# Layer 0's weight splits ahead of the expert choice, the second duo's input behind the gates

**Profile.** How to read it: one execution, slowest core, us unless ns; L and a number is a source line. 1 busy time by engine, 2 the same in 40 slices (tenths; PEclk the granted TensorE clock), 3 DMA queues, 4 the chain that set the end, 5 groups by cost and what they waited for, 6 DMA issues and landing times.

```text
span 633.0 us, 10021 instructions
## 1 busy us (share of the span) xinstructions
PE 622.3 (98%) x3912; PEld 562.8 (89%) x3912; DVE 409.1 (65%) x628; ACT 330.0 (52%) x430; POOL 6.0 (1%) x15
## 2 busy tenths in 40 slices
PE   8999999999999999999999999999999999999996
PEld 6978888888888888899999999999999999999996
DVE  4672422232143454998878979979969979969752
ACT  5341121121112443786686677776766766866551
POOL 1200000000000000000000000000000000000000
PEclk9999999999999999999999999999999999999999
DMA  7722292243216874997875776785786776565311
GB/s 282 319 67 100 76 353 71 67 168 131 68 66 200 296 230 172 370 374 249 310 241 208 299 236 209 301 245 202 298 239 225 295 236 220 177 225 205 129 68 67
DMA packets 49809, 131.25 MB, mean 207 GB/s; under 512 B 5730, under 2 KB 23138, under 8 KB 48738
## 3 DMA queue, kind: packets, MB, share of 16 engines
q1 hardware_dynamic: 45442, 122.75, 55.7%
q10 hardware_dynamic: 4320, 7.87, 3.3%
HBM read 105.43 MB, written 25.17 MB: 206 GB/s over the span
## 4 chain that ended last, share of the span: by engine, by line
PE 94%; DMA 3%; ACT 1%; DVE 1%; SPq 1%; issue 0%; POOL 0%; ACTq 0%
PE sums L339 94%; DMA in<-x 1%; DMA w_raw<-in_w 1%; DVE w_lo L692 0%; ACT w_hi L533 0%; SPq L207 0%; PE sums L429 0%; DVE in L698 0%; ACT stage L616 0%; SPq L219 0%; POOL w_raw L332 0%; ACT in L541 0%; DVE x_stage L767 0%; ACT x_stage L561 0%; ACT gatedT_hi L554 0%
## 5 line engine op out<-in xcount | busy, mean ns | idle before, releaser
L339 PE MATMUL sums<-in,hi_ring 128*128 128x256 f32 (+1 forms) x1536 | 261.5, 319 | 0.8 <-DMA in<-x 0.8
L339 PEld LDWEIGHTS sums<-in,hi_ring 128*128 128x128 f32 x1536 | 219.9, 191 | 17.7 <-DMA in<-x 1.0
L793 DVE TENSOR_TENSOR lo_ring<-raw,hi_ring 128x1024 fp32r<-128x1024 f32 x128 | 156.1, 1220 | 21.7 <-ACT hi_ring L582 21.1
L582 ACT ACTIVATE hi_ring<-raw 128x1024 fp32r<-128x1024 f32 x128 | 134.7, 1053 | 28.5 <-DVE raw L781 20.2
L339 PE MATMUL sums<-in,lo_ring 128*128 128x256 f32 x1024 | 143.3, 283 | 0.0
L339 PEld LDWEIGHTS sums<-in,lo_ring 128*128 128x128 f32 x1024 | 135.9, 191 | 5.0
L339 PE MATMUL sums<-in,w_hi 128*128 128x512 f32 x512 | 136.4, 398 | 1.5 <-ACT in L541 0.7
L339 PEld LDWEIGHTS sums<-in,w_hi 128*128 128x128 f32 x512 | 92.9, 188 | 19.6 <-issue 1.4
L781 DVE TENSOR_TENSOR raw<-raw,w_full 128x1024 f32<-128x1024 f32 x64 | 78.1, 1220 | 26.0 <-ACT raw L571 25.7
L767 DVE TENSOR_TENSOR x_stage<-sums,x_stage 128x512 fp32r<-128x512 f32 x32 | 22.1, 691 | 112.4 <-ACT x_stage L561 112.4
L561 ACT ACTIVATE x_stage<-sums 128x512 fp32r<-128x512 f32 x32 | 19.1, 597 | 136.2 <-PE sums L339 132.9
(11 more groups left out here) (76 smaller groups left out, 272.1 us busy)
## 6 DMA issues: line engine op xcount, KB each, us to landing
raw<-in_mask SPq DMA_DIRECT2D x64, 512.0 KB, 4.5
raw<-in_w SPq DMA_DIRECT2D x64, 512.0 KB, 3.9
x<-x_stage SPq DMA_DIRECT2D x64, 256.0 KB, 2.7
in<-x SPq DMA_DIRECT2D x8, 2048.0 KB, 8.7
raw_x<-in_x SPq DMA_DIRECT2D x16, 512.0 KB, 6.9
out<-stage ACTq DMA_DIRECT2D x30, 256.0 KB, 4.2
w_raw<-in_w SPq DMA_DIRECT2D x8, 512.0 KB, 12.2
w_full<-in_w SPq DMA_DIRECT2D x8, 512.0 KB, 4.6
```

The lines of the kernel that those rows point to most:

```text
L339: mm = pe.matmul(o, w, v, start=first and n == 0, stop=last and n == len(parts) - 1, skip_group_check=True)
L582: act.activation(hi_ring[:, q % RING, :, :], raw[:, q % RAW_RING, :, :], ACT.Copy).then_inc(hi_ready, 1)
L793: dve.tensor_tensor(lo_ring[:, q % RING, :, :].rearrange(flat), raw[:, q % RAW_RING, :, :].rearrange(flat), hi_ring[:, q % RING, :, :].bit ...
```

**Old kernel.**

| | before |
|---|---|
| time, median of 3 | 634.37 us |
| the profiled execution | 634.76 us, span 633.0 us |
| TensorE matmul busy | 622.3 us, 98% |
| VectorE busy | 409.1 us, 65% |
| ScalarE busy | 330.0 us, 52% |
| GpSimd busy | 6.0 us, 1% |
| TensorE's share of the chain that ended last | 94% |
| TensorE busy, 42 to 60 us | 16.68 of 18 us |
| TensorE busy, 60 to 250 us | 190.00 of 190 us |
| granted TensorE clock over the span | 0.998 |

**Reference program.**

```python
logits = einsum('btd,ed->bte', x, Wr) + 5.0 * one_hot(language_ids)
topw, topi = top_k(logits, 2)
gates = sum(one_hot(topi) * softmax(topw), axis=-2)
h = einsum('btd,erd->bter', x, A)
x = x + einsum('btd,od->bto', x, W) + 2.0 * einsum('bter,bte,eor->bto', h, gates, B)
# layer 1: x + x @ (W1.T) + b + coeff[b] * (x @ (2*mask[b] - 1))
# layer 2: x + x @ weight[ids[b]].T        layer 3: x + 2 * A3[ids[b]] @ (B3[ids[b]] @ x)
```

**Modification.** All of layer 0's weight tiles 4 to 7 are split directly behind b0, ahead of `copy_down` and `gap_exp` on ScalarE and ahead of `choose` and `gate` on VectorE. The four splits of the second duo's input, which stood behind the first four evictions of duo 0, now stand two on each side of `split_gated(0)`. At the start of the tile stream, `sign` and `finish` of tile 8 come ahead of the split of tile 7 and no longer behind it. No load is moved.

```diff
@@ ScalarE: def split_tile(q) @@
-                if OT < q + 1 < len(TILES):
+                if OT <= q + 1 < len(TILES):
                     sign(q + 1)
@@ ScalarE: order of calls @@
             act.activation(b0_hi[:, :], b0_raw[:, :], ACT.Copy).then_inc(b0_hi_ready, 1)
-            split_w0(4)
+            for i in range(4, OT):
+                split_w0(i)
             copy_down(0)
             gap_exp(0)
-            split_w0(5)
+            split_x(1, 0)
+            split_x(1, 1)
             split_gated(0)
-            split_w0(6)
-            split_w0(7)
+            split_x(1, 2)
+            split_x(1, 3)
             for n in range(DUOS):
                 for i in range(OT):
                     evacuate0(n, i)
                     if n + 1 < DUOS:
-                        if i < QUARTERS:
+                        if n > 0 and i < QUARTERS:
                             split_x(n + 1, i)
...
-            sign(OT)
             for q in range(OT, len(TILES)):
@@ VectorE: order of calls @@
+            for i in range(4, OT):
+                split_w0(i)
             choose(0)
-            split_w0(4)
             gate(0)
-            split_w0(5)
+            split_x(1, 0)
+            split_x(1, 1)
             split_gated(0)
-            split_w0(6)
-            split_w0(7)
+            split_x(1, 2)
+            split_x(1, 3)
             for n in range(DUOS):
                 for i in range(OT):
                     evacuate0(n, i)
                     if n + 1 < DUOS:
-                        if i < QUARTERS:
+                        if n > 0 and i < QUARTERS:
                             split_x(n + 1, i)
...
-            finish(OT)
             for q in range(OT, len(TILES)):
```

**Effect.** About level: a run takes 0.16% less time than it did.

The changed kernel takes 633.04 us (median; 631.78 to 634.71) against 634.11 us before, measured beside it: a ratio of 0.9984 with a 95% interval of 0.9978 to 0.9990, that is 1.07 us faster by the medians, 0.6 to 1.4 us by the interval. It lies at the median of its kernel, whereas the profiled execution of the kernel before, 634.76 us, lay 0.65 us above its own; so the 1.7 us between the two spans must not be read as the gain.

What follows compares the result with a forecast made beforehand. TensorE, busy 98% of the span, was taken to bound the kernel; closing its 1.32 us wait, plus a few tenths of matmul pacing, less a tenth or two at the eviction, gave 1.4 us: 633.0 us, range 632.2 to 634.3 us.

Steps and rivals of the forecast that it cites:

- TensorE bounds the kernel, and a closed gap passes to the end: Whole kernel: TensorE is busy 98% of the span and runs without waits to 200 us, so nothing behind returns the gain.
- The size of the gap: TensorE before the second duo's first down product: 1.32 us wait closes, plus few tenths pacing, less a tenth or two: 1.4 us.
- Faster by more than 0.2%: Whole kernel's time: chance 0.56 of faster by over 0.2%, against 0.38 for within 0.2% and 0.06 for slower.
- Four weight splits of 1.18 us end near 29.2 us: VectorE in layer 0: the splits fill its idle time from 24.49 to 27.75 us; choosing starts about 1.5 us late.
- is reached with 0.3 us to spare: VectorE before gatedT_lo: two parts of the second duo's input end near 37.7 us, 0.3 us before it is wanted at 37.96.
- The time of 633.0 us: Whole kernel: expected time 633.0 us, range 632.2 to 634.3 us.
- The strongest way to the other side: Layer 0: slowed splits or late input delay gatedT_lo, up products and evictions 1 to 2 us; about 635.0 us; slower: 0.06.
- The move of sign and finish in the tile stream counts zero: Start of the tile stream: exchanging tile 8's sign and finish with tile 7's split falls where ScalarE waits for VectorE; zero.

**Why the prediction was right, and which of its steps were not.**

**The main cause.** The change removes the only wait of TensorE between 30 and 45 us: the first down product of the second duo no longer waits for its input's low part, which lies over the raw weights and so had to follow the last weight splits. In the first profile after the change it starts at 42.29 us and not at 43.74 us, the stretch between the transposes of the first and the second duo is 37.67 us instead of 39.28 us, and the whole kernel takes 633.04 us instead of 634.11 us (ratio 0.9984, 0.9978 to 0.9990). With the tile stream put back as it was and the new order of layer 0 alone, the gain was 1.7 us and in a second timing 1.3 us (ratios 0.9973 and 0.9980); with the move in the tile stream alone there was none (1.0007, 0.9997 to 1.0017).

**TensorE bounds the kernel, and a closed gap passes to the end.** This step was right. TensorE is busy without a break from 60 to 250 us in both traces, and the first pair of profiles keeps the difference to the end: 1.58 us at the second duo's transposes, 1.66 us at the last matmul group.

**The size of the gap: 1.32 us idle plus a few tenths, less a tenth or two, 1.4 us in sum.** For the gap this was slightly low: where VectorE comes in time, it is worth 1.6 us. For the time it was too high: 1.07 us by the medians (0.6 to 1.4 us). Faster by more than 0.2% had been called likelier than within 0.2%; the measured 0.16% is within, though its interval reaches over the line. With the weights moved but the input split where it was, only 1.02 us of the 1.6 us came, since then the input's low part waits behind an eviction (42.49 us for the first product); the splits of the input before the evictions bring the other 0.6 us.

**Four weight splits of 1.18 us end near 29.2 us, so choosing starts 1.5 us late.** Missed by 0.3 to 0.4 us: they took 5.15 us and ended at 29.61 us, and choosing started 1.78 us late (29.53 us instead of 27.75 us). The cause is VectorE's splits meeting GpSimd's adds of the identity to the raw weights. In the first profile after the change, the split that starts at 24.46 us (one instruction; columns are shortest, median and longest ns, then first and last start), and the last two:

```profile
L693 DVE TENSOR_TENSOR w_lo<-w_raw,w_hi x1: 1478/1478/1478, 24.5 to 24.5; 128x1024 fp32r<-128x1024 f32 x1
...
L693 DVE TENSOR_TENSOR w_lo<-w_raw,w_hi x2: 1211/1212/1212, 27.3 to 28.4; 128x1024 fp32r<-128x1024 f32 x2
```

and GpSimd's timeline of the same kernel:

```profile
23.91 0.95 POOL L332 TENSOR_TENSOR w_raw<-w_raw,ident 128x128 f32<-128x128 f32 x1 [0.45 <-DMA w_raw<-in_w]
25.51 0.75 POOL L332 TENSOR_TENSOR w_raw<-w_raw,ident 128x128 f32<-128x128 f32 x1 [0.65 <-DMA w_raw<-in_w]
```

The two splits that began while an add was still running take 1478 ns each, the two behind the last add 1212 ns, and GpSimd's last add takes 0.75 us, against 0.45 us before the change, when VectorE was idle there. Which of the two began first matters. In the kernel with the new order of layer 0 and the old tile stream, a split began 0.04 us ahead of an add and kept its time, and the add took 1507 ns (VectorE's timeline, then the add by itself):

```profile
24.48 1.22 DVE L694 TENSOR_TENSOR w_lo<-w_raw,w_hi 128x1024 fp32r<-128x1024 f32 x1
```

```profile
L332 POOL TENSOR_TENSOR w_raw<-w_raw,ident x1: 1507/1507/1507, 24.5 to 24.5; 128x128 f32<-128x128 f32 x1
```

The Trainium skill, "SBUF — State Buffer", section "Who interferes with whom", says that a VectorE instruction with two inputs in SBUF contends with a GpSimd instruction that reads SBUF; the trace agrees.

**gatedT_lo (the low part of the turned gates that the up products need) is reached with 0.3 us to spare, so the gates and up products keep their times.** This is the step that failed. The spare time was 0.18 us in the first profile, and, more important, it was taken as a fixed number. Before the change choosing starts when TensorE ends the down products, 3.26 us after VectorE has gone idle; weight loads later by the 1.75 us that choosing varied by in these experiments would still have fitted into that idle time (worked out, not profiled). After the change nothing lies idle there: VectorE works without a pause from the split of weight tile 3 to the gates, and choosing starts 9.37 to 9.55 us after GpSimd's add on that tile. So it starts with the loads: 15.0, 16.0 and 16.8 us after TensorE's first matmul of weight tile 1 in three profiles of the same changed kernel, and the gain at the second duo's transposes is 1.62, 1.24 and 0.51 us. In the last of them TensorE waits 0.43 us for the gates and 0.38 us for gatedT_lo. That such waits occur and what they cost is shown; that they make up the whole difference between 1.6 us and the timed gain is not, though their mean, 1.12 us, is near what was timed, and the changed kernel timed twice more gave 0.9984 and 0.9987.

**The time of 633.0 us.** It was met, 633.04 us, and partly by luck. A gap taken 0.2 us too small and a loss of about half a microsecond taken as none leave 0.3 us too much gain; and the kernel before was counted as 634.37 us, where it took 634.11 us beside the changed one, which hides those 0.3 us.

**The strongest way to the other side: GpSimd's adds slow the splits, or the second duo's input lands late, and gatedT_lo slips.** It named the right place and partly the right means, GpSimd's adds; the other means came from the weight loads and not from the second duo's input. The edge is real: with all four parts of the input ahead of gatedT_lo instead of two, the kernel takes 636.26 us against 634.10 us (ratio 1.0023, 1.0010 to 1.0036). In two of its three profiles the changed kernel slips over it too, by 0.4 and 1.1 us, less than the 1.6 us that the closed gap is worth.

**The move of sign and finish in the tile stream counts zero.** Borne out as far as the runs go: with that move alone the ratio was 1.0007, and beside the changed kernel on one chip the old stream was 0.32 us faster by means, plus or minus 0.51 us, which shows nothing. Each of these times leans to a small cost, but the traces show none where the move acts: from the second duo's transposes to the end of the span, 557.0 us in each of three profiles with the old stream and 556.9 us in the mean of eight with the moved one (556.2 to 557.3). With one part of the input moved behind gatedT_lo and one behind the first eviction, to give VectorE spare time, the gain was 1.7 and 1.5 us (ratios 0.9973 and 0.9976). That this is better than the changed kernel fits the mechanism, but the direct comparison, 0.57 us plus or minus 0.69 us, doesn't prove it.

**What to carry to other kernels.**

Work put into the idle time of a side engine ties everything behind it on that engine to the inputs of that work: ask what released the engine before and what releases it now, and whether that (here a load) moves from one execution to the next. Spare time read from one profile is one sample, and so is the time that its execution took; where less than a microsecond is left, compare several executions, counted from a common event on the bounding engine. When a buffer is reused, its last reader's place in the order sets the first writer's, and both have to be moved to get the whole gain (here 1.0 and 0.6 us).

**What the runs showed of the hardware.**

- With all four parts of the input ahead of gatedT_lo, TensorE had no matmul for 2.64 us after a stretch of full clock, with four transposes and eight matmuls between it and an earlier wait of 0.59 us. The granted clock was 1.00 up to 42 us, 0.63 from 42 to 43 us, 0.50 from 43 to 44 us and 0.58 from 44 to 46 us, that is the 1.2 GHz level for most of it, before it was 1.00 again from 46 us, the 2.4 GHz level. Matmuls of 512 columns came every 0.43 us instead of every 0.23 us. This added about 1.4 us to the wait (seven matmuls, an estimate from the two spacings) in the profiled execution, the slowest of twelve. Waits of 0.29 to 1.32 us in the same stretch of the other kernels left the clock at 1.00. The Trainium skill, "TensorE: Matmul & The Clock Gate", section "What's actually happening", has these two levels, with the clock set by how busy the engine has lately been; the trace agrees with both.
- VectorE's split of 128x1024 took 1478 ns when it began while an add of GpSimd on 128x128 was running, and 1212 ns without one; begun ahead of the add it kept 1.22 us, and the add took 1507 ns instead of 0.45 us.
- The landing of the same weight load, issued in the same order, varied from one execution to the next. In the first and third profiles of the changed kernel the last five weight loads were issued from 7.76 and 7.81 us on, and GpSimd's add for weight tile 3 started at 20.09 and 21.25 us. With all four parts of the input ahead it started at 21.84 us, those loads having been issued from 8.42 us on.
